# A selective-scan decoder layer on eight cores: the products b_x move from GpSimd to VectorE

**Profiler page.** One profiled execution on the slowest core, in us unless ns is written; L12 is line 12 of the kernel. 1 busy time (PEld: TensorE's weight loads), 2 busy tenths in 40 slices (PEclk: granted clock), 3 DMA queues, 4 the chain that ended last, 5 costly groups with the idle time before them and its releaser, 6 DMA issues.

```text
span 244.4 us, 2725 instructions; the slowest of 8 cores (240.4 to 244.4 us)
## 1 busy us (share of the span) xinstructions
PE 202.7 (83%) x922; PEld 138.1 (57%) x922; DVE 202.5 (83%) x213; ACT 134.5 (55%) x264; POOL 141.0 (58%) x57
## 2 busy tenths in 40 slices
PE   7798989389685799949969999984398979899980
PEld 7322534255473756745665774754385679767630
DVE  0195799999999999999999999999994458666654
ACT  2375954752793552853664574375442787299320
POOL 1001695569969996999999999999400112000002
PEclk9999689958999555785875555795557799999997
DMA  6997593010130012021025000040005999700002
GB/s 150 293 262 252 77 299 142 19 69 0 43 43 22 23 43 43 0 43 46 1 80 178 21 27 0 0 151 20 0 0 157 268 322 347 284 0 4 0 1 86
DMA packets 6270, 23.33 MB, mean 95 GB/s; under 512 B 848, under 2 KB 1232, under 8 KB 4464
## 3 DMA queue, kind: packets, MB, share of 16 engines
q1 hardware_dynamic: 5504, 19.88, 27.5%
q10 hardware_dynamic: 752, 3.28, 4.4%
HBM read 22.60 MB, written 0.56 MB: 95 GB/s over the span
## 4 chain that ended last, share of the span: by engine, by line
PE 30%; POOL 25%; issue 20%; DVE 15%; ACT 5%; DMA 3%; POOLq 0%; DVEq 0%; ACTq 0%
POOL b_x L346 21%; PE bank L1085 6%; PE bank L1097 5%; PE bank L1106 5%; DVE h L695 4%; DVE h L632 4%; PE bank L1038 3%; DMA ctx_delta<-inT_dram 3%; POOL rs L352 2%; PE bank L946 2%; PE bank L996 2%; PE bank L978 2%; POOL nm L354 2%; DVE b_x L654 1%; DVE ctx_delta L660 1%
## 5 line engine op out<-in xcount | busy, mean ns | idle before, releaser
L346 POOL TENSOR_TENSOR b_x<-u,b_row 128x1024 f32<-128x1024 f32 x30 | 116.1, 3905 | 12.2 <-DVE h L695 7.0
L695 DVE TENSOR_TENSOR_SCAN h<-d_a,b_x 128x1024 f32<-128x1024 f32 x32 | 101.6, 3214 | 0.5 <-ACT d_a L466 0.5
L1106 PE MATMUL bank<-ones 128*128 128x128 f32 x164 | 27.6, 320 | 21.3 <-DVE acc L706 20.0
L466 ACT ACTIVATE d_a<-ctx_delta,a_neg 128x511 f32<-128x511 f32 x64 | 41.1, 728 | 4.3 <-issue 3.5
L1106 PEld LDWEIGHTS bank<-ones 128*128 128x128 f32 x164 | 24.4, 224 | 30.4 <-DVE acc L706 24.9
L474 ACT ACTIVATE probs<-bank,neg_max 128x128 f32<-128x128 f32 x64 | 18.3, 371 | 38.6 <-DVE neg_max L713 38.6
L1050 PE MATMUL bank<-ident,h 128*128 128x128 f32 x128 | 25.0, 361 | 0.0
L706 DVE SCALAR_TENSOR_TENSOR acc<-bank,c_cols,acc 128x512 f32<-128x512 f32 x32 | 22.3, 736 | 3.1 <-PE bank L1050 3.1
L996 PE MATMUL bank<-xT_k,qT 32*128 32x256 f32 x64 | 24.6, 518 | 0.0
L1019 PEld LDWEIGHTS bank<-v_aug,pT 128*128 128x128 f32 x128 | 22.4, 264 | 0.2 <-issue 0.2
L1050 PEld LDWEIGHTS bank<-ident,h 128*128 128x128 f32 x128 | 22.5, 195 | 0.0
(11 more groups left out here) (136 smaller groups left out, 286.6 us busy)
## 6 DMA issues: line engine op xcount, KB each, us to landing
w_raw<-w_dram SPq DMA_DIRECT2D x5, 1024.0 KB, 10.2
b_row<-b_scratch SPq DMA_DIRECT2D x16, 256.0 KB, 3.4
w_raw<-w_dram ACTq DMA_DIRECT2D x2, 1024.0 KB, 5.6
ctx_delta<-w_dram SPq DMA_DIRECT2D x2, 1024.0 KB, 10.4
u<-w_dram SPq DMA_DIRECT2D x2, 1024.0 KB, 11.8
xT_k<-xT_dram SPq DMA_DIRECT2D x1, 1024.0 KB, 11.8
x<-x_dram SPq DMA_DIRECT2D x1, 1024.0 KB, 17.5
xT_k<-w_dram SPq DMA_DIRECT2D x1, 1024.0 KB, 16.2
```

Source lines behind the costliest of these rows:

```text
L346: nc.gpsimd.tensor_tensor(b_x[:, n % 2, halves(i)], u[:, halves(i)], b_row[:, n % BROWS].unsqueeze(1).to_broadcast([P, EH, S]), ALU.mult)\
L466: last = nc.scalar.activation(da[:, n % 2, c, 1:S], delta[:, c, 1:S], ACT.Exp, scale=a_neg[:, c, n:n + 1])
L695: nc.vector.tensor_tensor_scan(flat(h[:, n % 2, halves(i)]), flat(da[:, n % 2, halves(i)]), flat(b_x[:, n % 2, halves(i)]), 0.0, ALU.mult, ...
L1106: mm(to[:, 0:P], ones[:], ones[:], start=True, stop=True)
```

**Starting point.**

| | before |
|---|---|
| time, median of 3 runs | 248.4 us (248.23 to 248.92) |
| span of the profiled execution, slowest core | 244.4 us (cores: 240.4 to 244.4) |
| busy PE / VectorE (DVE) / ScalarE (ACT) / GpSimd (POOL) | 202.7 / 202.5 / 134.5 / 141.0 us |
| chain that ended last, by engine | PE 30%, POOL 25%, issue 20%, DVE 15% |
| its longest line | POOL b_x, 21% |
| products on POOL (L346) | 30, 116.1 us busy, mean 3905 ns |
| scans on DVE (L695) | 32, 101.6 us busy, mean 3214 ns |

**Computes.**

```python
def step(state, xs):
    d_t, B_t, C_t, u_t = xs
    dA = jnp.exp(d_t[..., None] * A)
    state = state * dA + (d_t * u_t)[..., None] * B_t[:, None, :]
    y_t = jnp.einsum('ben,bn->be', state, C_t)
    return (state, y_t)
...
x = _layernorm(x + attention(x, ...))
x = _layernorm(x + state_space(ctx_1024, x, ...))     # z = x gates it
x = _layernorm(x + ternary_ffn(x, ...))
```

**Change tried.** All 32 products are made by VectorE. Those of index 0 stay where they were, those of index 1 follow ahead of the first scan, and those of index n + 1 come after the gathers of step n, one step ahead of their scans. `POOL_INPUTS`, computed from `DVE_INPUTS`, becomes empty, so GpSimd keeps only the additions of the bias rows, the two corrections of `lost()` and the roots. The load of the weights that overwrite `u` waits on VectorE's counter instead of GpSimd's.

```diff
-DVE_INPUTS = [(0, 0), (0, 1)]
+DVE_INPUTS = [(n, i) for n in range(DS) for i in range(2)]
...
                 elif STAGE[k] == SCAN_STAGES + 1:
-                    sp.wait_ge(bx_done, len(POOL_INPUTS))
+                    sp.wait_ge(dbx_done, len(DVE_INPUTS))
...
                 step_sizes(i)
                 weighted(i)
                 inputs(0, i)
+            for i in range(2):
+                inputs(1, i)
             for n in range(STEPS):
                 if 2 <= n < DS:
                     for i in range(2):
...
                     for i in range(OT):
                         gather(n - 1, i)
                 for i in range(2):
-                    if n + 1 < DS and (n + 1, i) in DVE_INPUTS:
+                    if 2 <= n + 1 < DS:
                         inputs(n + 1, i)
```

**Estimate beforehand.** VectorE alone was to bound the state loop once GpSimd's products moved; 1.8 us lost in the loop less 2.2 us gained in the opening gave -0.4 us, so 248.0 us, 8 times in 10 between 245.4 and 250.6.

**After the run.** The kernel needs nearly the same time, 0.44% less.

| | before | after |
|---|---|---|
| time, median of 20 runs each | 248.62 us | 247.11 us |
| ratio, 95% interval | | 0.9956 (0.9935 to 0.9977) |
| span of the profiled execution, slowest core | 244.4 us | 243.9 us |
| VectorE (DVE) busy / GpSimd (POOL) busy | 202.5 / 141.0 us | 204.1 / 25.0 us |

What follows compares the result with a forecast made beforehand.

Steps and rivals of the forecast that it cites:

- the scans' 3214 ns as stretched by GpSimd: State loop: VectorE looks full only because its operations stretch beside GpSimd; a scan pair takes 5.84 us there, 4.46 us alone.
- The opening, the term that was off: Up to the third pair of scans: first two pairs lose GpSimd's contention, so the third pair starts 2.2 us earlier.
- two new products of 1.14 us against the shorter delta sum: Before the first scan: 2.28 us of products paid for by the delta sum falling from 3.44 to about 1.2 us.
- waits for PE's scores and transposes: Opening, after the first pairs lose contention: PE is then waited for, limiting the third pair's gain to 2.2 us.
- The loop: From the third pair to the gather ahead of the last products: 114.4 us against 112.64 us, 1.8 us more.
- the last products are hidden: Loop's end: last pair starts 2.28 us later, hidden because the last gather already waited 3.10 us for PE.
- Who sets the pace: State loop: with 30 products added, VectorE alone sets the pace.
- The slower case that was named: Strongest way to end slower: opening stays tied to PE and ScalarE, none of the 2.2 us kept, time 250.2 us.

**Why the prediction was right in direction, with the opening's gain too small and a wait in the wrong place.**

**The main cause.** By its ratio to the kernel before (0.9956, 0.9935 to 0.9977) the changed kernel is 1.1 us faster; the medians are 248.62 and 247.11 us. It is what is left of a gain of 2.8 us in the opening (up to the third pair of scans, index 2's) and a loss of 1.7 us in the loop behind it. The gain comes from the products of index 1: beside each of them on GpSimd VectorE's own work took 2.2 us longer (3.44 instead of 1.22 us for the delta sum, 6.65 instead of 4.47 us for the first pair of scans), and VectorE makes one in 1.14 us. With these two alone moved to VectorE the kernel took 245.54 us, ratio 0.9892 (0.9843 to 0.9940), 2.7 us less than before. With the other 28 moved and index 1 left on GpSimd it took 250.25 us, ratio 1.0079 (1.0039 to 1.0120), 2.0 us more. The change as made is the sum of a good small part and a bad large part, which loses because VectorE then has no slack in which to hide its work on the attention's windows.

**Direction and size.** Forecast was 0.4 us faster, a change that the measured interval of 0.6 to 1.6 us leaves out. The prediction gave "faster" a chance of 0.38 and "slower" 0.35, so it hardly chose between them.

**Why VectorE stayed as busy.** The prediction read the scans' 3214 ns as stretched by GpSimd. That held: alone they take 2272 ns each. A GpSimd product and a VectorE scan or product, each reading two tensors from SBUF, hold each other up. With 16 idle GpSimd products put beside the changed kernel a step took 10.91 instead of 8.55 us and the kernel 266.17 us in its one run, 19.1 us more, while row maxima and gathers, which read PSUM, kept their times. Of the two products of a step one fits beside those; the two together cost VectorE 2.36 us. Two products of VectorE's own cost 2.28 us, so a plain step won only 0.1 us (8.67 to 8.55). The Trainium skill, "SBUF — State Buffer", section "Who interferes with whom", says that the two engines share one pair of ports under an exclusive lock, that a VectorE instruction with two inputs in SBUF contends with a GpSimd instruction that reads SBUF, and that the order of issue decides who is blocked. The trace agrees: the delta sum of 1.22 us took 3.44 us beside a GpSimd product, its own time and 2.2 us more, and the gathers took 0.74 us in either kernel.

**The opening, the term that was off.** The prediction had the third pair of scans 2.2 us earlier; on the median core it was 2.8 us (22.74 against 25.57 us after the first product). It had rightly set two new products of 1.14 us against the shorter delta sum (3.44 to 1.22 us, as read), and so the first scan at its old place. What was then gained was the first pair, 6.65 to 4.47 us, as index 1's second product no longer ran beside it: with index 1 alone moved the third pair started 2.1 us earlier. The second pair lost its stretch too (6.98 to 4.46 us), and with it went a wait of 0.5 us for ScalarE's decay ahead of the third pair. Of these 3.0 us the two products of index 2, which VectorE now makes between the two pairs, took 2.3 us, and 0.7 us was left.

Here the prediction's mechanism was wrong. Its sum has the products of index 1 in the opening, those of 3 to 14 in the loop and those of 15 hidden at the end, but index 2's nowhere; what the two pairs gain beyond 2.2 us, some 2.5 us, it let waits for PE's scores and transposes use up. On six of the eight cores VectorE waited no more than 0.1 us for PE there, on the other two 0.9 and 1.6 us, and on these the third pair came only 2.0 and 1.1 us earlier than before's median. That the forecast of 2.2 us came near is luck: a wait that mostly did not come stood in for a cost of about its size that was left out.

**The loop.** Forecast were 1.8 us lost from the third pair to the gather ahead of the last products; measured were 1.7 us. From the third pair to the last one it is 139.35 - 22.74 us, less 2.27 for the last products, or 114.34, against 138.22 - 25.57 = 112.65 in before. The loss is mainly the windows: in before, a window step and the one behind it took 17.56 us together, barely more than two plain steps, and in after 19.51, because VectorE has no slack in which its 2.4 us of window work could hide. Two such windows in this stretch make 3.9 us. The first step lost another 0.9 us, as its pair had been stretched less than the later ones (5.84 against 6.87 us), and the steps of a lone context 0.2 us. Off this 5.0 us go 1.0 us that six plain steps gained and 2.3 us for the last products, which belong to the end. In before GpSimd was off with the roots for 4.3 us each time, which read one column and stretched little: the pair of scans beside them took 4.64 us, and so the step behind the window 6.46 instead of 8.67 us. Most of the 4.3 us looks like the roots' own wait for the scans, as the same two operations took 0.55 and 0.19 us behind the loop. That this is what made the window cheap is read from the trace and wasn't tried by itself.

**The end.** That the last products are hidden held. The last pair starts 2.3 us later behind them, but the last gather waits 0.5 us for PE instead of 2.4 us (medians of the cores), and comes 0.9 us earlier than before on the median core, close to the 1.1 us of the time.

**Who sets the pace.** The prediction had VectorE alone. That holds by a narrow margin: with four indices' products cut to a sixteenth VectorE gave back 7.9 us, and the kernel only 4.3 us (242.77 us). On seven of eight cores the next window came late by 2.7 to 4.0 us. On core 7 VectorE waited there 3.7 us for PE, which at a granted clock of 0.50 (the lower of its two levels, 1.2 GHz) needed 8.0 us for a plain step. That is hardly under VectorE's 8.55 us in the changed kernel, and over its 6.59 us in the shortened one, so PE fell behind.

**The slower case that was named**, 250.2 us with the opening tied to PE and ScalarE and nothing of its gain kept, did not come. The 250.25 us of the kernel that left index 1's products on GpSimd is near it by another way: there the opening wasn't changed, and the loop's loss stood alone.

**What to carry to other kernels.**

Where GpSimd and VectorE both read two tensors from SBUF, ask what a GpSimd instruction costs VectorE, not how long it takes: here 2.2 us where nothing else lay beside it, 1.2 us per product in the loop, where one of two fits beside reads from PSUM, against 1.14 us for VectorE to do it itself. So move first the work that GpSimd does beside a stretch where VectorE's next instruction is such a one and everything waits for it (here the opening, 2 products and 2.7 us), and leave on GpSimd what fits beside reads from PSUM or work that comes now and then: moving the other 28 products gave part of the gain back. The smaller move, index 1 alone, has the lower median, 245.54 against 247.11 us.

**What the runs showed of the hardware.**

- Who is stretched depends on who starts first. With GpSimd's product starting 0.25 us after the second scan, the pair took 4.47 us; with the product started 1.1 us ahead of the first scan it took 6.65 us.
- Small operations of GpSimd wait too. The two of a root took 2.54 and 1.74 us beside scans and 0.55 and 0.19 us behind the loop, and stretched the pair of scans only from 4.46 to 4.64 us.
- The record of a blocked instruction holds its wait: on core 7 GpSimd's products are between 2.38 and 4.42 us long in before, VectorE's own between 1.21 and 3.38 us beside 16 idle GpSimd products. A busy share made of such records isn't work. VectorE's busy time was 202.5 us before and 204.1 us after, with 30 products more.
- For the same 1024 elements a product costs VectorE 1.14 us from start to start and holds it up by 2.2 us when GpSimd makes it. The Trainium skill, "GPSIMD Engine Reference", section "Key points", has VectorE as structurally about twice as fast at elementwise work; the shortest records of the product agree, 2.38 us on GpSimd and 1.21 us on VectorE.
